# Rebuilding the opening of a two-layer language-model tower: gathers, norms and the first scan steps

## The chip, the cores and the metric

The kernel runs on one core of one Trainium2 chip. The metric is the device time of one execution in microseconds (us). The core's engines are TensorE (PE, with its weight loads as PEld), VectorE (DVE), ScalarE (ACT), GpSimd (POOL) and SyncE (SP, which only issues transfers here). All matmuls are in fp32, of which one shows as two records in the trace.

## What is computed

2048 tokens (16 tiles of 128) run through two layers, each of a mixer and a mixture of experts. The part that matters here is the first mixer and what stands ahead of it:

```python
emb = tok_table[token_ids] + seg_table[segment_ids] + pos_table   # D = 192, two segments
h = (emb - mean) * rsqrt(var + 1e-5) * gamma + beta
x = layernorm(h)                       # the mixer's input and its residual
hn = x * rsqrt(mean(x*x) + 1e-6) * w_norm1
z = (hn @ W_in.T) * sigmoid(hn @ W_gate.T)          # 384 channels
dt_in, Bm, Cm = split(z @ W_xproj.T)                # 96, 16, 16
dt = softplus(dt_in @ W_dt.T + b_dt)
h_t = exp(dt * A) * h_(t-1) + dt * z * Bm           # a scan per channel and state, 128 steps
y = (h_t . Cm) + D_skip * z
```

Then the mixer's output projection, an RMS norm and a gated MLP, the first experts, attention and the second experts follow; none of them is edited.

## The kernel before

The tokens are worked in four chunks of four tiles (512 tokens). The rows of a chunk enter TensorE transposed: `nr` (normalized rows) is turned into `xTF`, then come three gate blocks, three z blocks, the low projection `xd`, three dt blocks and the two blocks for B and C. The order on every engine is written out by hand, and engines meet at semaphores.

**The scan loop.** A chunk has 24 pairs (96 in all). For pair k TensorE spreads u = dt * z over the states (`spread_u`), VectorE multiplies by B (line 1800) and scans (line 1805, 128 x 1024), ScalarE has made the decay factors with Exp out of `raw` (`decay`, line 834), GpSimd weighs the states with C (`weigh_hidden`, line 577), and TensorE sums them (`sum_states`). `raw` holds dt broadcast over 16 states: SP stores dt to HBM in 12 transfers a chunk (`store_dt`) and loads it back with a broadcast (`spread_dt`). Buffers for `dec`, `hid` and `raw` are three deep. Between pairs every engine does pieces of the next chunk's entry and of the last chunk's exit (`work_at`), and TensorE fills gaps with idle matmuls (`keep_busy`).

**The opening.** GpSimd gathers rows of the token table and of the segment table, tile by tile in turn, for chunks 0 and 1 before it does anything else; it adds segment and position rows (lines 451, 457: `embed_sum`, `embed_pos`), VectorE normalizes (`embed_norm`, lines 1572 to 1586), GpSimd multiplies by gamma and adds beta (lines 462, 467), and VectorE normalizes again and takes the RMS root (`embed_rows`). Chunk 1 runs the same way while TensorE does chunk 0's projections. Softplus is |v| and relu(v) by ScalarE for all three blocks, Exp and Ln over 1536 columns, and three sums on GpSimd (`add_steps`) with three products u (`scale_z`). Only then does SP store dt and load it back for the first pair.

Rows of chunks 2 and 3 are gathered, summed and scaled in pieces between chunk 0's pairs on GpSimd: for each chunk two root chains (`embed_root` "h" and "x", some 17 small instructions each on 4 columns) and a third like them for the RMS (`embed_rms`); ScalarE applies them (`embed_apply`). VectorE takes the statistics in `tile_moments`.

The twelve weights of the first layer count on one semaphore `s_wa`, which TensorE waits for before the first gate.

## Time and profile before

| | us |
|---|---|
| median of three runs | 1622.62 |
| lowest and highest run | 1616.92, 1623.18 |
| the profiled execution, its time | 1612.07 |
| its span, first to last instruction | 1610.3 |

The profile is of one execution. Busy time over the span was PE 82%, DVE 48%, ACT 35% and POOL 33%, but these are means over stages with different limits. The mean granted TensorE clock was 0.883 of full speed. In the rows, "idle before <-" names how long the engine did nothing ahead of that instruction and who released it.

### The profile page before, as it was taken

The numbers are of one execution on the slowest core, as the hardware profiler recorded it, in microseconds if no ns is written. First come the engines' busy times: TensorE is split into PE (matmuls) and PEld (weight loads), VectorE is DVE, ScalarE is ACT, GpSimd is POOL, SyncE is SP. The second block draws the span as 40 slices with busy tenths as digits, with TensorE's granted clock in tenths as the row PEclk, the third lists the DMA queues.
The fourth block names the chain that finished last, engine by engine and source line by source line (L and its number), as shares of the span: only waits on it lengthen the run. The fifth ranks groups of instructions, "written<-read, shape, count | busy, mean of one in ns | idle before, by whom it ended". The sixth has DMA issues, their size and how long they took to land.

```text
span 1610.3 us, 21680 instructions
## 1 busy us (share of the span) xinstructions
PE 1328.1 (82%) x6312; PEld 838.6 (52%) x6313; DVE 779.0 (48%) x1503; ACT 556.5 (35%) x943; POOL 537.2 (33%) x564
## 2 busy tenths in 40 slices
PE   0548799999999874699996678998989889999992
PEld 0223343353354463599996364574756755555551
DVE  1376688778687854111111644537345432333333
ACT  0355366867745310133222221504315011222220
POOL 6358788677776562011111000000000160112111
PEclk9957898999899885799998668788897799999996
DMA  5155264454453114899995000000000243545423
GB/s 136 20 131 126 58 167 115 123 132 114 124 123 94 51 60 115 244 284 279 275 272 177 27 0 1 1 0 0 0 1 1 84 136 104 168 134 163 155 82 130
DMA packets 69700, 177.33 MB, mean 110 GB/s; under 512 B 9952, under 2 KB 34272, under 8 KB 69440
## 3 DMA queue, kind: packets, MB, share of 16 engines
q1 hardware_dynamic: 41216, 137.01, 29.6%
q10 hardware_dynamic: 19584, 21.33, 4.8%
q0 software_dynamic: 8832, 18.17, 3.7%
q8 instruction: 32, 0.52, 0.1%
q14 instruction: 36, 0.29, 0.1%
HBM read 154.16 MB, written 22.31 MB: 110 GB/s over the span
## 4 chain that ended last, share of the span: by engine, by line
PE 59%; DVE 9%; issue 9%; POOL 7%; POOLq 6%; ACT 3%; DMA 3%; DVEq 2%; ACTq 1%; SPq 1%
PE ps L1042 33%; PE ps L1173 3%; PE ps L1374 3%; PE ps L1474 3%; PE ps L1356 2%; PE ps L1353 2%; POOL ew_in L577 2%; PE ps L1354 2%; PE ps L1187 2%; PE ps L1203 2%; POOLq L682 2%; DVE arena L1805 2%; POOL ew_out L577 1%; PE ps L1364 1%; PE ps L1466 1%
## 5 line engine op out<-in xcount | busy, mean ns | idle before, releaser
L1805 DVE TENSOR_TENSOR_SCAN arena<-arena,ps 128x1024 f32<-128x1024 f32 x96 | 219.5, 2287 | 36.2 <-ACT arena L834 14.6
L677 POOL DMA_INDIRECT token<-arena,ids_i x88 | 84.8, 964 | 409.1 <-DVEq L1966 207.5
L1042 PE MATMUL ps<-xTF,wreg 96*128 96x512 f32 x352 | 197.6, 707 | 3.8 <-ACT arena L955 2.7
L1173 PE MATMUL ps<-arena,pick 32*128 32x512 f32 x384 | 117.9, 702 | 48.1 <-DVE arena L1805 36.4
L531 POOL TENSOR_SCALAR x_all<-row_f 128x4 f32<-128x4 f32 (+2 forms) x5 | 1.2, 243 | 432.0 <-DVEq L1716 432.0
L1800 DVE TENSOR_TENSOR ps<-ps,arena 128x1024 f32<-128x1024 f32 x96 | 116.9, 1217 | 37.8 <-PE ps L1173 36.5
L1042 PE MATMUL ps<-xT,wreg 96*128 96x512 f32 (+3 forms) x296 | 129.0, 583 | 7.5 <-DVEq L2027 5.4
L577 POOL TENSOR_TENSOR ew_in<-arena 128x1024 f32<-128x1024 f32 x48 | 112.5, 2352 | 63.9 <-PE ps L1187 34.5
L1042 PEld LDWEIGHTS ps<-xTF,wreg 96*128 96x128 f32 x352 | 73.7, 223 | 94.7 <-issue 88.8
L577 POOL TENSOR_TENSOR ew_out<-arena 128x1024 f32<-128x1024 f32 x48 | 112.5, 2354 | 27.5 <-PE ps L1187 11.3
L834 ACT ACTIVATE arena<-arena,wreg 128x508 f32<-128x508 f32 x128 | 84.5, 710 | 55.0 <-DVE arena L1805 31.4
L1042 PE MATMUL ps<-arena 96*128 96x128 f32 (+1 forms) x720 | 98.4, 293 | 2.9 <-issue 2.9
L1042 PEld LDWEIGHTS ps<-arena 96*128 96x128 f32 (+1 forms) x720 | 94.5, 191 | 4.6 <-issue 4.6
L1042 PEld LDWEIGHTS ps<-xT,wreg 96*128 96x128 f32 (+1 forms) x296 | 56.9, 202 | 74.9 <-issue 58.9
L1042 PE MATMUL ps<-wreg,arena 128*128 128x192 f32 x480 | 90.0, 344 | 6.1 <-DVE arena L2012 5.4
L1042 PEld LDWEIGHTS ps<-wreg,arena 128*128 128x128 f32 x480 | 85.3, 203 | 8.5 <-issue 6.2
L1957 DVE TENSOR_TENSOR arena<-arena,ps 128x512 f32<-128x512 f32 x48 | 33.0, 687 | 108.9 <-ACT arena L1005 108.9
L1913 DVE COPY arena<-ps 96x256 f32<-96x256 f32 x40 | 16.8, 421 | 141.4 <-PE ps L1307 138.0
L1173 PEld LDWEIGHTS ps<-arena,pick 32*128 32x128 f32 x384 | 31.3, 199 | 99.0 <-issue 97.7
L955 ACT ACTIVATE arena<-ps 128x512 f32<-128x512 f32 x32 | 19.0, 597 | 182.2 <-PE ps L1042 182.1
L1203 PE MATMUL ps<-cst 128*128 128x256 f32 x272 | 78.8, 426 | 3.7 <-ACT arena L762 3.7
L1203 PEld LDWEIGHTS ps<-cst 128*128 128x128 f32 x272 | 54.1, 210 | 42.4 <-issue 30.8
(264 smaller groups left out, 2336.0 us busy)
## 6 DMA issues: line engine op xcount, KB each, us to landing
arena<-dt SPq DMA_DIRECT2D x64, 512.0 KB, 4.7
ew_in<-dt SPq DMA_DIRECT2D x32, 512.0 KB, 4.5
arena<-in_e_all SPq DMA_DIRECT2D x16, 896.0 KB, 5.4
ew_out<-in_e_out SPq DMA_DIRECT2D x20, 675.0 KB, 6.8
arena<-in_e_out SPq DMA_DIRECT2D x20, 675.0 KB, 7.2
ew_in<-in_e_low ACTq DMA_DIRECT2D x48, 256.0 KB, 2.6
ew_in<-in_e_in SPq DMA_DIRECT2D x20, 576.0 KB, 7.5
arena<-in_e_in SPq DMA_DIRECT2D x20, 576.0 KB, 6.6
```

The source lines that it names most:

```text
L577: pool.tensor_tensor(hc[k % 4].rearrange("p (x t) -> p x t", x=2), hid[k % 3].rearrange("p (x t) -> p x t", x=2), Ct[c % 2].rearrange("p ( ...
L677: pool.indirect_dma_start(token_rows[m], bass.IndirectOffsetOnAxis(ids_i[k][:, 0:1], 0), yb[k], None)\
L682: pool.drain().then_inc(s_ybf[k], 1)
L834: act.activation(o[:, :, 1:P], t[:, :, 1:P], ACT.Exp, scale=neg_a[:, j:j + 1]).then_inc(s_dec, 1)
L1042: last = pe.matmul(o, lhs, rhs, start=(n == 0), stop=(n == len(pairs) - 1))
L1173: last = pe.matmul(ps[:, U_BANK[k % 2] + x, :], pick[r, K_U + i * P:K_U + (i + 1) * P], uT[c % 2][r, g, :], start=True, stop=True)
L1203: pe.matmul(ps[:, b, 0:2 * P], ident, cst[:, 0:2 * P], start=True, stop=True)
L1374: last = pe.matmul(ps[:, 5 + 2 * k, 0:D], midT1[k][:, f * P:(f + 1) * P], arena[:, ds(at + EW + EXP_IN + f * D, D)], start=(f == 0), stop= ...
L1474: last = pe.matmul(ps[:, 1, h * (HD + 1):(h + 1) * (HD + 1)], pT[t % 2][:, h, :], vr[:, t, h, :], start=True, stop=True)
L1800: ve.tensor_tensor(bx, bx, Bt[c % 2].rearrange("p (a t) -> p a t", a=1).broadcast_to((P, 2, CN)), ALU.mult)
L1805: ve.tensor_tensor_scan(hid[k % 3], dec[k % 3], bx.rearrange("p x t -> p (x t)"), 0.0, ALU.mult, ALU.add)\
L1957: ve.tensor_tensor(mid1[k], mid1[k], ps[:, 2 * k + 1, :], ALU.mult).then_inc(s_mid1, 1)
```

## The change

- Only token rows are gathered, tiles 0 and 1, then 2 and 3, then chunk by chunk, all of them ahead of the scan loop. The two segment rows come as one broadcast load. VectorE makes their difference and adds the first one to the position rows; ScalarE writes difference * segment id for tiles 4 to 15 into `x_rows`, VectorE adds the whole base for tiles 0 to 3.
- VectorE does chunk 0's embedding alone (`first_rows`): both norms, gamma and beta, with four 192-wide instructions a step. Since the second norm's RMS follows from its variance, one root chain on 8 columns gives both factors (`embed_roots` on GpSimd for the later chunks). ScalarE scales rows for TensorE straight from `h_rows`.
- GpSimd does the sums and position rows of all of chunks 1 to 3 before the scan loop.
- Small loads are issued by ScalarE too; five weights come first on `s_wa`, the seven others count on `s_wb`, which TensorE waits for at pair 26.
- Chunk 0's softplus goes by groups: relu and the sums on VectorE, Ln a group at a time; Exp's table is loaded ahead by a one-column Exp.
- Pairs 0 to 2 get dt spread by TensorE into PSUM (`edec`), and ScalarE's decay reads it there; pairs 3 on go through HBM as before.
- TensorE runs `warm` matmuls at three places of the opening.

```diff
             def spread_dt(k):
                 c, g, i, half = place(k)
-                if k % 8 == 0:
+                if k % 8 == 0 or k == 3:
                     sp.wait_ge(s_dtw[g], 64 * (c + 1))
-                if k >= 3:
+                if k >= 6:
                     sp.wait_ge(s_dec, 2 * (k - 2))
...
-            for g in range(DG):
+            for g in range(2):
                 store_dt(0, g)
+            for k in range(3, 6):
+                spread_dt(k)
+            store_dt(0, 2)
...
-            def embed_rms(c):
-                pool.tensor_tensor(pt, e_rstd[:, :], e_rstd[:, :], ALU.mult)
...
-                root(x_rms[:, c * CT:(c + 1) * CT], pt, RMS_EPS)
-                pool.sem_inc(s_rms, 1)
+            def embed_roots(c):
+                pool.wait_ge(s_mom, moments_done(f"x{c}"))
+                scale, shift = xs[:, c - 1, 0:2 * CT], xs[:, c - 1, 2 * CT:4 * CT]
+                root(scale, mve[:, :, 1], LN_EPS, both=True)
+                for x in range(2):
+                    mine = slice(x * CT, (x + 1) * CT)
+                    pool.tensor_tensor(shift[:, mine], mve[:, :, 0], scale[:, mine], ALU.mult)
                 pool.drain()
+                pool.tensor_scalar(shift, shift, -1.0, None, ALU.mult)
+                pool.drain().then_inc(s_ready, 1)
...
-            embed(0)
-            embed(1)
+            embed((0, 1), s_emb[0])
+            embed((2, 3), s_emb[3])
+            embed(range(CT, 2 * CT), s_emb[1])
...
+            embed(range(2 * CT, 3 * CT), s_emb[2])
+            pool.wait_ge(s_seg, 2)
+            pool.wait_ge(s_emb[1], CT * 16)
             embed_sum(1)
             embed_pos(1)
+            pool.wait_ge(s_fn, 1)
+            embed(range(3 * CT, 4 * CT), s_emb[3])
+            embed_root("h1")
+            pool.wait_ge(s_emb[2], CT * 16)
+            embed_sum(2)
             pool.wait_ge(s_fn, 2)
             embed_gamma(1)
             embed_beta(1)
-            for g in range(DG):
-                add_steps(0, g)
-            for g in range(DG):
-                scale_z(0, g)
+            embed_pos(2)
+            pool.wait_ge(s_emb[3], (2 + CT) * 16)
+            embed_sum(3)
+            embed_pos(3)
+            embed_roots(1)
...
+            act.wait_ge(s_seg, 1)
+            for t in range(CT, B):
+                act.activation(x_rows[:, t, :], seg_d, ACT.Copy, scale=seg_f[:, t:t + 1])
...
+                    if k < 3:
+                        bank = filled("edec", 0, 2 * k + x)
+                        t = ps[:, bank, :].rearrange("p (b t) -> p b t", b=CT)
+                        act.activation(o[:, :, 1:P], t[:, :, 1:P], ACT.Exp, scale=neg_a[:, j:j + 1])
...
+            for g in range(DG):
+                enter_gate(0, g)
+            embed_apply(1)
+            act.wait_ge(s_ready, 1)
+            act.activation(xs[:, 2, 0:1], cst[:, C_ID:C_ID + 1], ACT.Exp)
+            enter_low(0, 0)
+            for g in range(DG):
+                act.wait_ge(s_uf, g + 1)
+                act.activation(tA[:, g, :], ps[:, g, :], ACT.Abs, bias=col[:, V_BDT + g:V_BDT + g + 1]).then_inc(s_sp, 1)
+            act.drain()
+            act.activation(tA, tA, ACT.Exp, scale=-1.0)
+            act.drain()
+            for g in range(DG):
+                act.activation(tA[:, g, :], tA[:, g, :], ACT.Ln, bias=1.0)
+                act.drain().then_inc(s_sp, 1)
...
+            warm(8)
+            pe.wait_ge(s_fn, 1)
+            warm(8)
             enter_turn(0, 0)
             enter_turn(0, 1)
-            pe.wait_ge(s_wa, 12 * 16)
+            pe.wait_ge(s_wa, 5 * 16)
...
+            warm(8)
+            pe.wait_ge(s_dt, 1)
+            for h in range(6):
+                _, g, i, half = place(h // 2)
+                r = slice(64 * half + 32 * (h % 2), 64 * half + 32 * (h % 2) + 32)
+                b = seat("edec", 0, h)
+                pe.matmul(ps[:, b, :], pick[r, K_U + i * P:K_U + (i + 1) * P], dtT[r, g, :], start=True, stop=True)\
+                  .then_inc(s_wfull[b], 1)
+                if h == 1:
+                    spread_u(0)
+                if h == 3:
+                    spread_u(1)
...
+            def first_rows():
+                rows = h_rows[:, 0:CT, :]
+                for landed, j in ((s_emb[0], 0), (s_emb[3], 2)):
+                    ve.wait_ge(landed, 2 * 16)
+                    ve.tensor_tensor(rows[:, j:j + 2, :], rows[:, j:j + 2, :], emb_add[:, j:j + 2, :], ALU.add)
...
+                rstd(yy[:, 0:CT], CT, LN_EPS, False)
+                ve.sem_inc(s_fn, 1)
+                for j in range(CT):
+                    ve.scalar_tensor_tensor(out=rows[:, j, :], in0=rows[:, j, :], scalar=mv[:, j, 0:1], in1=row[:, R_GAM:R_GAM + D],
+                                            op0=ALU.subtract, op1=ALU.mult)
...
+                moments(rows, CT)
+                ve.tensor_scalar(vv[:, 0:CT], mv[:, 0:CT, 1], LN_EPS, None, ALU.add)
+                ve.tensor_scalar(vv[:, CT:2 * CT], mv[:, 0:CT, 1], 1.0 + RMS_EPS, LN_EPS * RMS_EPS, ALU.mult, ALU.add)
+                inverse_root(yy[:, :], 2 * CT)
+                for j in range(CT):
+                    ve.tensor_scalar(nr[:, j, :], rows[:, j, :], mv[:, j, 0:1], yy[:, CT + j:CT + j + 1], ALU.subtract, ALU.mult)
+                ve.drain().then_inc(s_hn, 1)
...
+            def first_sums(g):
+                ve.wait_ge(s_sp, DG + g + 1)
+                ve.tensor_tensor(dtT[:, g, :], dtT[:, g, :], tA[:, g, :], ALU.add)
+                ve.drain().then_inc(s_dt, 1)
+                ve.tensor_tensor(uT[0][:, g, :], dtT[:, g, :], zT[0][:, g, :], ALU.mult).then_inc(s_u, 1)
...
-            embed_norm(1, 1)
-            embed_rows(1, 1)
+            first_steps()
+            ve.wait_ge(s_femb, 1)
+            whole_moments(1)
+            for g in range(DG):
+                first_sums(g)
             for k in range(NCH * PAIRS):
```

Inside the scan loop the gathers and sums of chunks 2 and 3 are gone; `embed_roots(2)` stands at pair 10 of chunk 0, `embed_roots(3)` at pair 2 of chunk 1, and `embed_root` "h2" and "h3", gamma, beta and the applications stay near their old pairs.

## Rows read from the trace of the kernel before

**Rows 1.** Stages: us, busy of PE, PEld, DVE, ACT, POOL, clock, DMA, GB/s.
```profile
99.69:223.54 123.85, 101.10 (x345) 43.65 (x346) 87.28 (x73) 64.12 (x95) 99.69 (x116) 0.81 0.47 117
223.54:331.34 107.80, 100.94 (x368) 40.03 (x368) 85.75 (x64) 78.60 (x110) 84.42 (x91) 0.92 0.50 132
444.86:1610.30 1165.44, 993.05 (x5124) 697.65 (x5122) 484.18 (x1160) 310.60 (x592) 226.78 (x242) 0.88 0.36 109
```

**Rows 2.** Timelines of PE, ACT, SP and DVE, from first operand to first scan.
```profile
51.76 1.92 PE L1072 MATMUL ps<-cst,nr 128*96 128x128 f32 x8 [51.76 <-ACTq L722]
54.58 13.99 PE L1042 MATMUL ps<-xTF,wreg 96*128 96x512 f32 x24 [0.90 <-ACTq L727]
...
63.46 0.60 ACT L731 ACTIVATE arena<-ps 128x512 f32<-128x512 f32 x1 [1.12 <-PE ps L1042]
72.35 0.60 ACT L741 ACTIVATE xTF<-ps 128x512 f32<-128x512 f32 x1 [8.29 <-PE ps L1042]
79.14 1.48 ACT L755 ACTIVATE arena<-arena 128x1536 f32<-128x1536 f32 x1
80.68 1.28 ACT L757 ACT_TABLE_LOAD   x1
...
84.89 7.68 SPq L381 DMA_DIRECT2D dt<-arena  x12
...
99.69 2.29 DVE L1805 TENSOR_TENSOR_SCAN arena<-arena,ps 128x1024 f32<-128x1024 f32 x1 [2.80 <-ACT arena L834]
```

**Rows 3.** POOL's timeline, opening: start, us, line, shape, idle before.
```profile
3.29 1.12 POOL L440 DMA_INDIRECT h_rows<-in_tok_tab,tok_i  x1 [2.87 <-DMA seg_i<-in_seg]
22.22 0.95 POOL L442 DMA_INDIRECT x_all<-in_seg_tab,seg_i  x1 [0.30 <-issue]
26.94 1.80 POOL L457 TENSOR_TENSOR h_rows<-h_rows,pos 128x768 f32<-128x768 f32 x1 [1.74 <-issue]
```

**Rows 4.** Timeline of DVE in the opening, first chunk's norms.
```profile
28.82 1.14 DVE L1572 BATCH_NORM_STATS2 st<-h_rows 128x6 f32<-128x192 f32 x4 [20.55 <-POOLq L458]
33.45 1.25 DVE L1586 TENSOR_SCALAR h_rows<-h_rows,mv,yy 128x192 f32<-128x192 f32 x4
38.62 1.14 DVE L1572 BATCH_NORM_STATS2 st<-h_rows 128x6 f32<-128x192 f32 x4 [3.93 <-POOLq L468]
```

**Rows 5.** POOL's groups, 99 to 224 us: count, busy, mean ns, idle before.
```profile
L577 POOL TENSOR_TENSOR ew_in<-arena 128x1024 f32<-128x1024 f32 x12 | 28.2, 2354 | 12.0 <-DVE arena L1805 10.5 <-issue 0.7 <-PE ps L1187 0.6
L457 POOL TENSOR_TENSOR h_rows<-h_rows,pos 128x768 f32<-128x768 f32 x2 | 3.6, 1800 | 0.0
```

**Rows 6.** Timeline of POOL: first and last instruction of one root chain.
```profile
112.98 0.22 POOL L474 TENSOR_SCALAR p_work<-mve 128x4 f32<-128x4 f32 x1
118.57 0.23 POOL L492 TENSOR_SCALAR e_shift<-p_work 128x4 f32<-128x4 f32 x1 [0.16 <-issue]
```

**Rows 7.** Timeline of DVE in chunk 0, instructions that waited long.
```profile
113.42 1.23 DVE L1800 TENSOR_TENSOR ps<-ps,arena 128x1024 f32<-128x1024 f32 x1 [1.38 <-PE ps L1173]
137.49 1.14 DVE L1625 BATCH_NORM_STATS2 st<-h_rows 128x6 f32<-128x192 f32 x4 [5.87 <-POOLq L468]
180.85 1.14 DVE L1625 BATCH_NORM_STATS2 st<-h_rows 128x6 f32<-128x192 f32 x4 [5.61 <-POOLq L458]
196.51 1.23 DVE L1800 TENSOR_TENSOR ps<-ps,arena 128x1024 f32<-128x1024 f32 x1 [3.19 <-PE ps L1173]
203.97 2.29 DVE L1805 TENSOR_TENSOR_SCAN arena<-arena,ps 128x1024 f32<-128x1024 f32 x1 [2.68 <-ACT arena L834]
```

**Rows 8.** DMA issues between 5.9 and 7 us: the third gather, us to landing.
```profile
h_rows<-in_tok_tab,tok_i POOLq DMA_INDIRECT x1, 7.8
```

**Rows 9.** DVE beside POOL: timelines near 88 us; the scan's line in chunk 0.
```profile
88.03 3.98 DVE L1586 TENSOR_SCALAR x_all<-h_rows,mv,yy 128x192 f32<-128x192 f32 x4
...
87.87 3.73 POOL L552 TENSOR_TENSOR arena<-arena 128x512 f32<-128x512 f32 x3 [0.18 <-issue]
...
L1805 DVE TENSOR_TENSOR_SCAN arena<-arena,ps x25: 2285/2287/2287, 99.7 to 223.5; 128x1024 f32<-128x1024 f32 x25
```

More of the change, by code:

```diff
@@ L329, in _ @@
                 sp.dma_start(dst, src).then_inc(s_wa, 16)
+            for dst, src in second:
+                sp.dma_start(dst, src).then_inc(s_wb, 16)
             def clear_gaps(m, ne):
@@ L436, in _, with embed @@
         def _(pool):
[L437 to L439 removed]
+            pool.wait_ge(s_idx, 16)
+            def embed(tiles, landed):
+                for t in tiles:
                     pool.indirect_dma_start(h_rows[:, t, :], None, tok_tab, bass.IndirectOffsetOnAxis(tok_i[:, t:t + 1], 0))\
[L441 to L443 removed]
+                        .then_inc(landed, 16)
             def spread_row(ap, n):
@@ L468, in embed_beta, with root @@
                 pool.drain().then_inc(s_femb, 1)
-            pv, ph, py, pt = [w[:, 0:CT] for w in p_work]
-            def root(out, var, eps):
-                pool.tensor_scalar(pv, var, eps, None, ALU.add)
+            pt = p_work[3][:, 0:CT]
+            def root(out, var, eps, both=False):
+                pv, ph, py, pt = [w[:, 0:2 * CT if both else CT] for w in p_work]
+                pool.tensor_scalar(pv[:, 0:CT], var, eps, None, ALU.add)
+                if both:
+                    pool.tensor_scalar(pv[:, CT:2 * CT], var, 1.0 + RMS_EPS, LN_EPS * RMS_EPS, ALU.mult, ALU.add)
                 pool.drain()
@@ L848, in work @@
                     jobs[what](c, x)
-            enter_scale(0)
-            for job, _ in opening[:12]:
-                if job[0] != "ez":
-                    work(job)
-            enter_softplus()
-            for job, _ in opening[12:]:
-                work(job)
+            for k in range(2):
+                enter_turn(0, k)
+            for g in range(DG):
[13 more added lines that the diff above has]
+                act.drain().then_inc(s_sp, 1)
             for k in range(3):
@@ L1617, in embed_rows @@
+            def first_rows():
[3 more added lines that the diff above has]
+                    ve.tensor_tensor(rows[:, j:j + 2, :], rows[:, j:j + 2, :], emb_add[:, j:j + 2, :], ALU.add)
+                    ve.drain()
+                    for t in (j, j + 1):
+                        ve.bn_stats(st[:, t, :], rows[:, t, :])
                 ve.drain()
-                ve.tensor_tensor(mv[:, 0:m, 1], tt[:, 0:m], mv[:, 0:m, 1], ALU.mult)
+                for j in range(CT):
+                    ve.bn_aggr(mv[:, j, :], st[:, j, :])
@@ new lines, in first_rows @@
+                for j in range(CT):
+                    ve.scalar_tensor_tensor(out=rows[:, j, :], in0=rows[:, j, :], scalar=yy[:, j:j + 1], in1=row[:, R_BET:R_BET + D],
+                                            op0=ALU.mult, op1=ALU.add)
+                ve.drain()
+                moments(rows, CT)
+                ve.tensor_scalar(vv[:, 0:CT], mv[:, 0:CT, 1], LN_EPS, None, ALU.add)
+                ve.tensor_scalar(vv[:, CT:2 * CT], mv[:, 0:CT, 1], 1.0 + RMS_EPS, LN_EPS * RMS_EPS, ALU.mult, ALU.add)
```

241 lines of the change are left out of this document (125 added, 116 removed).

## The prediction

> **What bounds the kernel now.** I read the page first, then a cut of the span into stages, then the timeline of each engine through the first 125 us, then the waits and the grouped instructions of the first scan chunk. The stage cut [rows 1] says where to look: the rest after 444.86 is 1165 us of TensorE work that the diff does not touch, so only what lies before 331 us can move. Of that the first scan starts at 99.69 [rows 2], and this prologue is one chain with nobody busy. GpSimd issues 16 gathers, token and segment rows in turn, every (22.22 - 3.29)/15 = 1.26 us [rows 3]; only behind the last does it add the first chunk's rows, and VectorE sits idle 20.55 us for that [rows 4]. VectorE and GpSimd then hand the chunk to and fro until TensorE gets its first operand at 51.76 [rows 2]. From there to the first scan it is one dependent chain: gates, projection, softplus on ScalarE, three sums on GpSimd, a store to HBM and a broadcast load back, decay, scan.
>
> In chunk 0 (99.69 to 223.54) the reader should see that GpSimd is the bound: 99.69 us busy of 123.85 [rows 1], and between its small instructions it also spends issue time. Its list there is 24 weighings of 2.354 [rows 5] and about 0.1 of handover (58.8), four 768-wide passes for sums and four for gamma and beta at 1.8, with the drain about 1.9 (15.2), three root chains of 118.57 + 0.23 - 112.98 = 5.8 [rows 6], with the handover 6.0, and the embed RMS chain like them (24), eight gathers at 1.26 (10.1), and nine 512-wide passes, which I estimate at 2/3 of a 768-wide one and with the drain 1.4 (12.6). That is 120.7 of 123.85. VectorE alone would need 24 times a product of 1.23 and a scan of 2.29 [rows 2, 7], 84.5; of its 39 us of waiting the long ones are for rows that GpSimd is late with (5.87 and 5.61 [rows 7]). Chunk 1 has TensorE at 100.94 of 107.80 [rows 1] and is bound there, GpSimd at 84.
>
> **The change: to TensorE's first operand.** The tokens' gathers go alone, tiles 0 and 1, then 2 and 3. I leave the first at 3.29 (one index load fewer to wait for is under a microsecond). The fourth is issued at 3.29 + 3 x 1.26 = 7.1 and lands 7.8 later, the latency of a gather amid the weight load [rows 8], at 14.9. What waits beside it is covered: the segment difference, the base rows and ScalarE's twelve row copies need only the small loads and end by about 12; uncovered they would cost some 3. VectorE now does the chunk alone: add 0.6; statistics and root 33.45 - 28.82 = 4.63 [rows 4], less 0.57 because half the statistics run earlier, so the mean and root are ready at 19.6; gamma and beta as two sets of four 192-wide instructions, 1.35 each with the drain, by the four of 1.25; statistics 1.7; one root for both norms, 3.2 (the 4.63 less the statistics, plus a second column group); scaling 1.35. Sum 8.95, end at 28.5. The move of work brings one conflict: GpSimd starts chunk 1's two passes as soon as tile 7 lands (about 3.29 + 7 x 1.26 + 7.8 = 19.9), just in front of VectorE's gamma. Such VectorE instructions stop while GpSimd runs a pass: four that take 1.25 took 3.98 beside passes of 3.73 [rows 4, 9]. So I add 2 x 1.8 = 3.6. The first operand comes at 32, against 51.76: **-19.7**. Bounds: 28.5 with no conflict, 35.6 with the conflict twice.
>
> **From the operand to the first scan.** Up to the projection's eviction nothing changes: 72.35 + 0.6 - 51.76 = 21.2. The warm-up matmuls stand in front of the wait for the operand. Without them the 24 gate and z records take 13.99, while the late ones come at 0.60 + 1.12 = 1.72 per four [rows 2], that is 10.3 in all: 3.7 is lost to the lower of the two clocks, 1.2 GHz against 2.4. The second warm-up ends about 26 and TensorE then idles 6 us, so I take that loss as still there; the bound is 0 to 3.7 back. (The Trainium skill, "TensorE: Matmul & The Clock Gate", section "HAM oscillation — how this bites in real kernels", says that an idle gap returns TensorE to the lower clock. By it the warm-up buys nothing here either, and only a shorter gap would bring the 3.7 back.)
>
> Then softplus. Today 80.68 - 72.35 = 8.33 runs from the eviction to the end of Exp, of which 0.6 is the eviction, 1.28 a table load and 1.48 Exp [rows 2], so 4.9 is six activations and their wait. Relu goes to VectorE and leaves three, paced by three step matmuls of 0.86 (two records each, at 1.72 per four), and the first one's start and the last Abs: 3.7. Exp's table is loaded ahead, behind the gates. So 21.2 + 3.7 + 1.5 = 26.4; Ln's load 1.28 and the first group's Ln 0.7 (a third of the whole, with the drain) give 28.4. (The Trainium skill, "ScalarE: Activation LUTs", section "Table sets: the hidden batching unit", says that one set holds exp and ln together, so that a switch between them needs no load. The trace differs: 80.68 is a load between them. By that rule the sum would be 1.3 us smaller.) VectorE's three sums and three products, six 512-wide instructions of about 0.65 (half the 1.23 of a 1024-wide one), make 3.9, then the pair's product 1.23 and gaps: the scan would start at 34 after the operand. Beside it ScalarE ends Ln at 29.9, reloads Exp's table (1.28) and decays from PSUM (1.6), 32.8: not the bound. GpSimd's root chain for chunk 1 runs over the six VectorE instructions; I add 0.5. 34.5 against 47.93: **-13.4**. What goes is the wait through HBM: 12 stores began at 84.89 [rows 2], and the scan waited until 99.69. Those stores and the loads of pairs 3 to 5 are still issued on SP, now behind each other: eight stores at 7.68/12 = 0.64 from 30 on, the load of pair 3 at 35, landed by 41; pair 3 needs it at 34.5 + 3 x 3.5 = 45. Covered by 4; if not, it shows as a wait of ScalarE for a load. The operation that no row shows, the edec matmul into PSUM and an Exp that reads PSUM, I bound between 0 and 2 by the spread of u and the decay that do exist.
>
> First scan at 32 + 34.5 = 66.5, **-33.2**.
>
> **Chunk 0.** Out of GpSimd's list go eight gathers (10.1), four passes for sums (7.6), and one of two root chains of x2 (6.0 twice becomes about 6.9): 22.8. 120.7 becomes 97.9. This is not all gained, as other waits stay: pair 3's product starts at 113.42 where 99.69 + 3 x 3.5 would be 110.2, since TensorE waits in order for the next chunk's operand, 3.2; the softplus of chunk 1 costs 3.19 and 2.68 [rows 7]; small ones 2. With three sets of statistics of 1.6 VectorE's own chain is 84.5 + 4.8 + 11 = 100. Two chains of 98 and 100 that do not line up: I take 103, bounds 98 and 112. **-21**. Order matters nowhere else: the scan itself does not stretch beside GpSimd (2285 to 2287 ns in all 25 [rows 9]), so more overlap costs VectorE nothing there. In chunk 1 another double root becomes one (5.1 of GpSimd); TensorE is the bound, I take half, **-2.5**.
>
> **Sum.** -33.2 - 21 - 2.5 = -56.7. The profiled execution took 1612.07 (span 1610.3 and 1.8 around it): 1555.4. The median of the three runs is 1622.62, 10.5 above that execution, and I carry this over: 1566.
>
> **The rivals.** (a) The bound of chunk 0 is passed on rather than removed: TensorE, in order between spreading and the next chunk's jobs, and ScalarE's queue keep it near 115. For it: TensorE is 101 of 124 busy and its granted clock there is only 0.81. Against: 39 us of VectorE's waits name GpSimd as the longest. -33.2 - 9 - 0 gives 1580. (b) More: no conflict on the first operand (3.6), the clock stays up (3.7), chunk 0 at GpSimd's sum (5): 1554. (c) ScalarE's apply of chunk 1 stands before the projection's eviction, and waits for GpSimd's root, itself behind four gathers and VectorE's statistics. By my times the root is ready 10.5 after the operand and the eviction due at 20.6; it decides from a delay of 10. Were GpSimd held by VectorE as long as it holds VectorE, and the operand late too, half the opening is lost: 1600. (d) On the other side: the granted clock of what follows falls. The rest has 993 us of TensorE at 0.88 [rows 1]; to eat 56.7 and 8 more it must be granted 0.88/(1 + 65/993) = 0.826. For it: the clock does follow gaps in TensorE's work, by stages. Against: no instruction there changes. (e) Nothing seen: within 8 us of before, if gathers land as late as the old chain did and GpSimd stays the bound.
>
> **How the numbers follow.** Forecast 0.62, (a) 0.15, (b) 0.14, (c) 0.04, (d) 0.03, (e) 0.02. The three runs spread 6.3 us, 0.4%, so 0.5% (8 us) is about what can be told from no change. The forecast's own range, from the bounds of the operand (-3.5, +3.6), the unknown Exp (2) and chunk 0 (-5, +9), is 1556 to 1580; taking in most of (a) and (b) it is 1549 to 1587. Faster 0.94 from the forecast and (a) to (c), with 0.01 off for their far ends; same 0.03; slower 0.03.
>
> **What would show it.** In the changed profile: first transpose near 32 and not 51.8; gamma instructions of VectorE longer than 0.31 us each beside GpSimd's passes at about 20; no ScalarE wait for a load before the first scan, which starts near 66; one table load between Exp and Ln; GpSimd about 80 us busy in a chunk 0 of some 103 us; the fourth pair late by 3 to 4 us still. I am wrong if chunk 0 keeps its 124, if the operand comes after 36, or if the stages after chunk 1 differ in length by more than a few us.

## The result and the profile after

| | before | changed |
|---|---|---|
| median, runs taken side by side | 1619.77 us (4 runs) | 1567.78 us (4 runs) |
| lowest and highest run | 1614.47, 1623.18 | 1559.44, 1577.83 |
| the profiled execution | 1612.07 | 1577.83 |

The ratio is 0.966, with a 95% interval of 0.9606 to 0.9713. The forecast was 1566. Of the changed kernel the profiled execution is the slowest of four, that of before lies below all its runs, so the two profiles differ by 34 us where the medians differ by 52. Two executions in the later comparisons ran in a slower state (1578.73 of "orders, no warm-up", 7098.48 of before), and the medians there are given without them. The page of the changed kernel begins so:

```profile
span 1575.8 us, 21711 instructions
PE 1349.1 (86%) x6372; PEld 860.4 (55%) x6373; DVE 774.3 (49%) x1468; ACT 562.1 (36%) x957; POOL 512.1 (33%) x544
```

The stage cut of the changed kernel has the columns of [rows 1]. Its five stretches are chunks 0 to 3, from first scan to first scan (chunk 3 to its last scan), and the rest:

```profile
62.65:167.65 105.00, 92.97 (x356) 40.93 (x358) 86.85 (x72) 65.37 (x98) 84.03 (x99) 0.92 0.51 133
167.65:273.25 105.60, 98.02 (x363) 40.30 (x363) 85.55 (x64) 78.97 (x110) 81.41 (x76) 0.94 0.53 134
273.25:391.54 118.29, 111.75 (x424) 47.75 (x423) 86.32 (x65) 82.68 (x117) 81.18 (x75) 0.91 0.43 114
391.54:508.88 117.34, 109.17 (x460) 57.28 (x458) 93.09 (x98) 53.73 (x86) 72.51 (x82) 0.93 0.35 88
508.88:1575.80 1066.92, 894.53 (x4665) 650.50 (x4664) 390.09 (x1063) 256.84 (x506) 154.50 (x160) 0.87 0.37 109
```

Against [rows 1], the first scan starts 37.0 earlier, chunk 0 is 18.8 shorter and chunk 1 is 2.2 shorter. GpSimd is 84.0 us busy in chunk 0 instead of 99.7. Chunks 2 and 3, which took 113.52 and 116.41 before, are 4.8 and 0.9 longer. So the last scan starts 52.4 earlier, at 508.88 instead of 561.27. The rest is 17.9 longer in this execution (1066.92 against 1049.03); the section on the forecast says why that is not counted.

The opening is read on the engines' timelines, against [rows 2] and [rows 4]. TensorE gets its first operand at 29.25 instead of 51.76, and the second group of warm-up matmuls (18.66) ends 4.63 before it:

```profile
18.66 5.95 PE L1233 MATMUL ps<-cst 128*128 128x256 f32 x16 [4.64 <-DVEq L1627]
29.25 1.94 PE L1098 MATMUL ps<-cst,nr 128*96 128x128 f32 x8 [4.63 <-DVEq L1697]
32.09 12.91 PE L1068 MATMUL ps<-xTF,wreg 96*128 96x512 f32 x24 [0.90 <-ACTq L734]
```

VectorE makes the chunk's rows. Of its two steps for gamma and beta (18.71 and 20.19) one is stretched; statistics follow. The first scan is at 62.65, and 78.36 is the product of the fourth pair (pair 3), late by 4.74:

```profile
18.71 1.41 DVE L1684 SCALAR_TENSOR_TENSOR h_rows<-h_rows,mv,row 128x192 f32<-128x192 f32 x4
20.19 2.67 DVE L1688 SCALAR_TENSOR_TENSOR h_rows<-h_rows,yy,row 128x192 f32<-128x192 f32 x4
22.93 1.14 DVE L1631 BATCH_NORM_STATS2 st<-h_rows 128x6 f32<-128x192 f32 x4
...
62.65 2.29 DVE L1909 TENSOR_TENSOR_SCAN arena<-arena,ps 128x1024 f32<-128x1024 f32 x1
...
78.36 1.23 DVE L1904 TENSOR_TENSOR ps<-ps,arena 128x1024 f32<-128x1024 f32 x1 [4.74 <-PE ps L1199]
```

GpSimd's two passes over chunk 1's rows lie beside them:

```profile
19.88 1.77 POOL L456 TENSOR_TENSOR h_rows<-h_rows,x_all 128x768 f32<-128x768 f32 x1 [1.49 <-DMA h_rows<-in_tok_tab,tok_i]
22.98 1.81 POOL L462 TENSOR_TENSOR h_rows<-h_rows,pos 128x768 f32<-128x768 f32 x1 [1.33 <-issue]
```

On ScalarE the softplus ends without the trip through HBM. The first decay reads PSUM at 59.42; the fourth pair's decay (69.00) waits 4.23 for its load, and behind it in the same queue stands the scaling of chunk 1's rows for TensorE (70.23):

```profile
53.12 1.48 ACT L876 ACTIVATE arena<-arena 128x1536 f32<-128x1536 f32 x1
54.66 1.28 ACT L879 ACT_TABLE_LOAD   x1
55.95 2.09 ACT L879 ACTIVATE arena<-arena 128x512 f32<-128x512 f32 x3
58.13 1.28 ACT L842 ACT_TABLE_LOAD   x1
59.42 0.68 ACT L842 ACTIVATE arena<-ps,wreg 128x508 f32<-128x508 f32 x1
...
69.00 1.33 ACT L848 ACTIVATE arena<-arena,wreg 128x508 f32<-128x508 f32 x2 [4.23 <-DMA arena<-dt]
70.23 1.84 ACT L728 ACTIVATE nr<-h_rows,xs 128x192 f32<-128x192 f32 x4
```

SP issues eight stores, then that load at 63.07:

```profile
57.84 5.18 SPq L384 DMA_DIRECT2D dt<-arena  x8
63.07 1.25 SPq L394 DMA_DIRECT2D arena<-dt  x2
```

### The profile page after: what moved, and what is told of

Its sections match the earlier page's. It is cut to its first block, busy times and chain, and to the rows that moved or that the text cites. A ratio compares the mean times of both kernels' runs of the same rounds, so it can differ in the third digit from the quotient of the medians.

```text
span 1575.8 us, 21711 instructions
## 1 busy us (share of the span) xinstructions
PE 1349.1 (86%) x6372; PEld 860.4 (55%) x6373; DVE 774.3 (49%) x1468; ACT 562.1 (36%) x957; POOL 512.1 (33%) x544
## 4 chain that ended last, share of the span: by engine, by line
PE 65%; DVE 10%; issue 5%; DMA 5%; ACT 3%; DVEq 3%; POOLq 2%; POOL 2%; ACTq 2%; SPq 1%
PE ps L1068 35%; PE ps L1428 4%; PE ps L1199 3%; PE ps L1528 3%; PE ps L1410 3%; PE ps L1407 3%; PE ps L1408 2%; DVE arena L1909 2%; DMA arena<-sorted 2%; PE ps L1229 2%; PE ps L1213 2%; PE ps L1418 2%; PE ps L1520 1%; DMA arena<-dt 1%; PE ps L1063 1%
## 5 line engine op out<-in xcount | busy, mean ns | idle before, releaser
L1068 PE MATMUL ps<-xTF,wreg 96*128 96x512 f32 x352 | 193.4, 694 | 3.8 <-ACT arena L981 2.8
L1068 PE MATMUL ps<-xT,wreg 96*128 96x512 f32 (+3 forms) x296 | 134.1, 601 | 7.5 <-DVEq L2138 5.4
L588 POOL TENSOR_TENSOR ew_in<-arena 128x1024 f32<-128x1024 f32 x48 | 112.5, 2355 | 57.2 <-PE ps L1213 40.8
L1199 PE MATMUL ps<-arena,pick 32*128 32x512 f32 x384 | 114.7, 669 | 15.3 <-DVE arena L1909 14.9
L981 ACT ACTIVATE arena<-ps 128x512 f32<-128x512 f32 x32 | 19.0, 597 | 182.0 <-PE ps L1068 181.9
L1031 ACT ACTIVATE arena<-ps 128x512 f32<-128x512 f32 x48 | 28.7, 597 | 128.5 <-PE ps L1411 128.5
```

The costliest lines, as they stand in the source:

```text
L588: pool.tensor_tensor(hc[k % 4].rearrange("p (x t) -> p x t", x=2), hid[k % 3].rearrange("p (x t) -> p x t", x=2), Ct[c % 2].rearrange("p ( ...
L1068: last = pe.matmul(o, lhs, rhs, start=(n == 0), stop=(n == len(pairs) - 1))
L1199: last = pe.matmul(ps[:, U_BANK[k % 2] + x, :], pick[r, K_U + i * P:K_U + (i + 1) * P], uT[c % 2][r, g, :], start=True, stop=True)
```

## The experiments

Times in the traces: "operand" is the start of TensorE's first transpose, "scan 0" and "scan 48" are the first scans of chunks 0 and 2, "last scan" is that of pair 95. The table has the two traces shown so far and all twelve further runs, two of which repeat a kernel. Seven of the twelve are a single execution of their kernel (before again, through HBM, no warm-up, GpSimd later, two chains, each order alone); they are read by their traces.

| kernel | operand | scan 0 | chunk 0 | chunk 1 | scan 48 | chunk 2 | last scan | rest |
|---|---|---|---|---|---|---|---|---|
| before | 51.76 | 99.69 | 123.8 | 107.8 | 331.34 | 113.5 | 561.27 | 1049.0 |
| before, again | 52.28 | 100.2 | 125.4 | 103.0 | 328.61 | 113.4 | 561.08 | 1052.6 |
| changed | 29.25 | 62.65 | 105.0 | 105.6 | 273.25 | 118.3 | 508.88 | 1066.9 |
| changed, again | 29.31 | 63.64 | 103.4 | 108.1 | 275.14 | 118.3 | 510.80 | 1063.1 |
| work in the loop | 30.07 | 64.41 | 117.0 | 104.7 | 286.17 | 118.5 | 522.05 | 1069.4 |
| both orders | 29.84 | 64.15 | 98.0 | 103.2 | 265.36 | 118.3 | 501.05 | 1056.0 |
| through HBM | 29.66 | 73.90 | 102.5 | 101.0 | 277.39 | 118.4 | 513.19 | 1056.7 |
| no warm-up | 29.90 | 63.68 | 104.2 | 102.5 | 270.36 | 118.3 | 506.03 | 1055.4 |
| GpSimd later | 27.61 | 64.40 | 104.1 | 107.9 | 276.42 | 118.3 | 512.11 | 1061.1 |
| two chains | 30.19 | 64.46 | 111.4 | 119.5 | 295.30 | 114.0 | 525.71 | 1059.3 |
| orders, no warm-up | 29.92 | 64.78 | 97.7 | 103.7 | 266.20 | 118.1 | 501.49 | 1057.4 |
| split chain | 29.62 | 64.06 | 102.5 | 101.0 | 267.58 | 115.2 | 500.21 | 1055.2 |
| first order alone | 29.61 | 63.43 | 100.0 | 103.6 | 267.02 | 113.7 | 496.12 | 1062.6 |
| second order alone | 30.82 | 64.96 | 101.2 | 112.5 | 278.69 | 113.9 | 508.80 | 1056.9 |

**The two kernels again.** No edit.

> The changed kernel once more, nothing edited. In its first profile the last of the 96 scans starts 52.4 us earlier than before (508.88 for 561.27), but the stretch from there to the end, which the diff does not touch, is 17.9 us longer (1066.9 for 1049.0), most of it in the first experts, where loads moved 232 GB/s for 266. Theory 1, drift: that stretch varies from execution to execution whatever the opening does. Then the stages of the opening repeat (first scan 62.7 within 0.5, chunk 0 105 within 1.5, chunk 1 105.6 within 2), and the stretch behind the last scan comes out anywhere from 1045 to 1070, with before_again in the same range. Theory 2, the change pays there: the stretch is 1062 or more here again and 1052 or less in before_again.

> The kernel before once more, nothing edited, for a second profile of it. Theory 1 (drift): first scan 99.7 within 0.5, chunk 0 123.9 within 1.5, the stretch from the last scan to the end anywhere from 1045 to 1070. Theory 2 (the change lengthens the experts' stage): the stretch stays at 1052 or less.

The changed kernel took 1575.07 against 1625.46 beside it (ratio 0.9682, 0.9633 to 0.9731), the one further run of before 1615.61. The changed kernel's stages up to scan 48 repeat to 1.0, 1.6 and 2.5, more loosely than was expected. Chunk 2 repeats to 0.1 in each kernel, and so its 4.8 is no scatter; what it is comes below. The rest came at 1063.1 for the changed kernel and at 1052.6 for before, which by these two traces alone is nearer to theory 2; the medians, in the section on the forecast, speak against it.

**Gathers and sums back in the scan loop.** Chunk 3's four gathers and the four passes for the sums of chunks 2 and 3 go back between chunk 0's pairs. VectorE's statistics that follow them move to the next pair and wait for them:

```diff
-            embed(range(3 * CT, 4 * CT), s_emb[3])
             embed_root("h1")
-            pool.wait_ge(s_emb[2], CT * 16)
-            embed_sum(2)
...
+                        if n == 0:
+                            pool.wait_ge(s_emb[2], CT * 16)
+                            embed_sum(2)
+                        if n == 1:
+                            embed_pos(2)
+                        if n in (3, 4):
+                            embed((3 * CT + n - 3,), s_emb[3])
...
+                        if n == 12:
+                            pool.wait_ge(s_emb[3], (2 + CT) * 16)
+                            embed_sum(3)
+                        if n == 13:
+                            embed_pos(3)
```

> Undoes one part of the change: the four gathers of chunk 3 and the four sum passes of chunks 2 and 3 are put back between chunk 0's pairs on GpSimd, at the places they had; the statistics wait for them as before. Theory of the prediction (GpSimd's list bounds chunk 0): the list grows by 4 x 1.26 + 4 x 1.9 = 12.6 us, and chunk 0 goes from 105 to 115 to 119; the first scan stays at 62.7 within 1. Rival (chunk 0 is no longer bound there, so its price is lower): 105 to 110.

Chunk 0 took 117.0, and the median 1585.02 (ratio 0.9734, 0.9668 to 0.9799). So 12.6 us of GpSimd's list (by the prediction's prices 4 x 1.26 and 4 x 1.9) cost 12.0 to 13.6: what is added to GpSimd's work in chunk 0 is paid about one for one. In the timeline of VectorE the two longest waits of the chunk now name GpSimd:

```profile
130.38 2.29 DVE L1918 TENSOR_TENSOR_SCAN arena<-arena,ps 128x1024 f32<-128x1024 f32 x1 [8.15 <-POOL ew_out L588]
138.63 1.14 DVE L1728 BATCH_NORM_STATS2 st<-h_rows 128x6 f32<-128x192 f32 x4 [5.96 <-POOLq L463]
```

The longest such wait in chunk 0 of the changed kernel is 1.41:

```profile
140.82 2.29 DVE L1909 TENSOR_TENSOR_SCAN arena<-arena,ps 128x1024 f32<-128x1024 f32 x1 [1.41 <-POOL ew_out L588]
```

The first scan came 0.8 to 1.8 later than in the changed kernel, where 1 at most was expected.

**Two root chains instead of one.**

```diff
-                root(scale, mve[:, :, 1], LN_EPS, both=True)
+                root(scale[:, 0:CT], mve[:, :, 1], LN_EPS)
+                pool.tensor_scalar(xv[:, :], mve[:, :, 1], 1.0 + RMS_EPS, None, ALU.mult)
+                pool.drain()
+                root(scale[:, CT:2 * CT], xv[:, :], LN_EPS * RMS_EPS)
```

> The two factors of the later chunks' norms are made by two root chains on 4 columns instead of one on 8. One chain is about 5 to 6 of GpSimd's time; one more of them stands in chunk 0 (one more in chunk 1, one ahead of the scan). If GpSimd's list still sets chunk 0, it takes 108 to 111 instead of 103.4 to 105.0. Rival: GpSimd is no longer the bound there, as TensorE's or VectorE's chain is as long, and chunk 0 stays within 1.5 of 105.

Chunk 0 took 111.4, 6.4 to 8.0 more. It is VectorE that waits, since its next statistics may begin only when the root before them is done. The first of the two waits below is for the chain ahead of the scan loop, the second for the one inside it (0.90 there in the changed kernel):

```profile
73.12 1.14 DVE L1725 BATCH_NORM_STATS2 st<-h_rows 128x6 f32<-128x192 f32 x4 [2.88 <-POOLq L524]
129.28 1.14 DVE L1725 BATCH_NORM_STATS2 st<-h_rows 128x6 f32<-128x192 f32 x4 [6.06 <-POOLq L524]
```

Chunk 1 grew by 11 to 14, about twice what one chain can cost. From pair 26 to 28 it took 21.1 instead of 11.6 to 14.1; TensorE waits 4.4 for ScalarE at its start, and the chunk's granted clock was 0.84 instead of 0.94. The run with the second order alone, below, shows such a wait and the clock behind it. The one execution took 1586.80.

**dt through HBM for all pairs.** Pairs 0 to 2 are stored and loaded as the others are:

```diff
-                    if k < 3:
-                        bank = filled("edec", 0, 2 * k + x)
...
+                    act.wait_ge(s_raw[k % 3], 16 * (k // 3 + 1))
+                    t = raw[k % 3][:, x * CN:(x + 1) * CN].rearrange("p (b t) -> p b t", b=CT)
```

> The first three pairs get dt through HBM again, as all others do; the rest of the change stays. If spreading by TensorE is what removed the wait in front of the first scan, SP issues twelve stores from 57.8 on (12 x 0.64 = 7.7, to 65.5), the first load lands 5.9 later as pair 3's does now, the decay takes 1.3, and the first scan starts near 72.7 instead of 62.7 to 63.6: +9 to +10. GpSimd gets ahead meanwhile, so chunk 0 gives some back and scan 48 starts 4 to 8 later than in the changed kernel. Rival: the opening was won by the gathers and softplus alone, and the loads would have been early enough: first scan +0 to +3.

The first scan came at 73.90, 10.3 to 11.3 later. On SP, ScalarE and VectorE, one line of each, the reader sees the twelve stores, the decay behind its load, and the scan behind the decay:

```profile
58.51 7.68 SPq L384 DMA_DIRECT2D dt<-arena  x12
...
72.54 1.33 ACT L837 ACTIVATE arena<-arena,wreg 128x508 f32<-128x508 f32 x2 [12.46 <-DMA arena<-dt]
...
73.90 2.29 DVE L1890 TENSOR_TENSOR_SCAN arena<-arena,ps 128x1024 f32<-128x1024 f32 x1 [10.67 <-ACT arena L837]
```

At scan 48 only 2.3 to 7.0 of it is left (277.39 against 275.14, 273.25 and the 270.36 of the run without warm-up). The step from pair 2 to pair 3 is 5.7 instead of 6.9 to 8.4, since that load now comes early enough, and chunk 1 was among the shortest. But chunk 0 gives back only 0.9 to 2.5 of it: its end, scan 24, is 8.5 to 9.3 later than in those three. The rest of the difference goes in chunk 1, which took 101.0 here and differs by 2.5 and 4.8 between two traces of one kernel, so this one trace doesn't show what the gain is worth behind chunk 0. The 1571.90 it took doesn't tell it from the changed kernel either.

**No warm-up matmuls.** The three calls of `warm(8)` are left out, and with them TensorE's wait between the first two.

> All three groups of warm-up matmuls are left out. If they buy what the trace shows in the 24 gate and z records (12.91 against 13.99 before) and a little at the first spreads, the 24 records take 13.9 to 14.1 and the first scan starts 1 to 2.5 later than 62.7 to 63.6. Rival 1: they hold the clock for the whole opening, and the first scan starts 4 or more later. Rival 2: they buy nothing, the records stay at 12.9.

The second rival holds. The 24 gate and z records take 12.89 without any warm-up, against 12.91 with it:

```profile
29.90 1.91 PE L1098 MATMUL ps<-cst,nr 128*96 128x128 f32 x8 [29.90 <-DVEq L1693]
32.72 12.89 PE L1068 MATMUL ps<-xTF,wreg 96*128 96x512 f32 x24 [0.90 <-ACTq L734]
```

The first scan is at 63.68, within the 62.65 to 64.96 of the other changed kernels that don't go through HBM. The time was 1563.38, one run. Over the twelve traces of changed kernels the 24 records took 12.9 to 14.0, and the warm-up doesn't sort them: 12.91 and 13.84 in the two of the changed kernel, 12.89 and 13.96 in the two without warm-up, 13.99 before [rows 2].

**GpSimd's first pass later.** It waits until VectorE has scaled chunk 0's rows:

```diff
+            pool.wait_ge(s_hn, 1)
             embed_sum(1)
```

> GpSimd's first pass over chunk 1's rows waits until VectorE has scaled chunk 0's rows for TensorE. If the second of VectorE's two gamma and beta steps is stretched by that pass and by nothing else (2.67 against 1.41 for the first), both take 1.4 and the first operand comes 1.2 to 1.4 earlier, near 28.0. Chunk 1's rows come some 9 later; ScalarE's apply for chunk 1 then stands in front of the projection's eviction only if it starts after 46, and the first scan moves by -1.3 if it doesn't. Rival, the prediction's price: the conflict costs 3.6, operand near 25.7. Rival on the other side: GpSimd's later rows hold ScalarE up and the first scan starts 3 or more later.

The conflict is gone and the operand is 1.6 to 1.7 earlier, at 27.61. The first scan is no earlier, at 64.40, and the one execution took 1575.24. One line each of VectorE, ScalarE and TensorE shows it:

```profile
20.06 1.40 DVE L1689 SCALAR_TENSOR_TENSOR h_rows<-h_rows,yy,row 128x192 f32<-128x192 f32 x4
...
45.50 1.86 ACT L713 ACTIVATE h_rows<-h_rows,e_shift,e_rstd 128x192 f32<-128x192 f32 x4 [6.18 <-POOLq L501]
...
49.52 4.54 PE L1249 MATMUL ps<-xTF,wreg 96*128 96x512 f32 x6 [1.94 <-ACTq L750]
```

ScalarE waits for GpSimd's root, its apply and a table load push the projection's eviction back, TensorE waits 1.94 instead of 0.72, and the six records of the dt blocks take 4.54 instead of 2.84. That is rival (c) of the prediction in small: from operand to first scan it took 36.8 instead of 33.4 and 34.3.

**Two orders changed.** Both, with the change's other parts kept: ScalarE scales chunk 1's rows ahead of the decay of pair 3, and SP issues the loads of pairs 21 to 23 ahead of the stores.

```diff
-                if c + 1 < NCH and n in (21, 22, 23):
-                    store_dt(c + 1, n - 21)
                 if k >= 6:
                     spread_dt(k)
+                if c + 1 < NCH and n in (21, 22, 23):
+                    store_dt(c + 1, n - 21)
...
+                    if k == 0:
+                        enter_scale(1)
                     if k + 3 < NCH * PAIRS:
                         decay(k + 3)
-                    if n == 0 and c + 1 < NCH:
+                    if n == 0 and 0 < c < NCH - 1:
```

> Two orders edited in the changed kernel. ScalarE scales the next chunk's operand before the decay of pair 3 and not behind it, and SP issues the loads of pairs 21 to 23 (45 to 47, 69 to 71) before the stores of the next chunk's dt and not behind them. Theory: chunk 0's remaining waits are orders on ScalarE and SP, no longer GpSimd's list. Then pair 3's product starts at about 74 and not 78.4 (its operand waited behind a decay that waited 4.2 for a load), the wait of 3.3 before pair 21's scan goes, and chunk 0 takes 97 to 100 us and not 105; chunks 1 and 2 lose 0 to 3 each. Rival, GpSimd's list binds again as soon as the others are out of the way: chunk 0 stays above 103. Second rival: the stores come later, so the first loads of the next chunk do, and what chunk 0 gains chunk 1 loses: scan 48 is where it was, at 273 within 2.

> Only the first of the two orders: ScalarE scales chunk 1's rows for TensorE before the decay of pair 3, which waits for a load. Theory: the step from pair 2 to pair 3 takes 3.5 instead of 6.9 to 8.4, the steps 20 to 23 stay as in the changed kernel (15.0 to 15.5 for three), chunk 0 takes 99.5 to 101. Rival: the load itself is late, and pair 3 waits for its own decay: the step stays at 6 or more.

> Only the second order: SP issues the load of each of pairs 21 to 23 of a chunk before the stores of the next chunk's dt. Theory: the steps 20 to 23 take 13 to 13.5 instead of 15.0 to 15.5, the step from pair 2 to 3 stays at 6.9 to 8.4, chunk 0 takes 101 to 103. Rival: the stores are late instead, and the next chunk's first pairs wait: chunk 1 grows by 2 or more.

With both, chunk 0 took 98.0 and the median was 1565.35 (ratio 0.9645, 0.9593 to 0.9698), against 0.9682 for the changed kernel beside it, whose interval overlaps; by the traces the last scan is 7.8 to 9.8 earlier. ScalarE now does the scaling while the load is under way:

```profile
67.59 1.86 ACT L728 ACTIVATE nr<-h_rows,xs 128x192 f32<-128x192 f32 x4 [1.32 <-POOLq L520]
70.20 1.33 ACT L848 ACTIVATE arena<-arena,wreg 128x508 f32<-128x508 f32 x2 [0.74 <-DMA arena<-dt]
```

Each order takes its own wait away (us from scan to scan, out of the traces):

```
pairs           changed  again  both  first alone  second alone
2 to 3             8.4    6.9   3.5       3.5          7.2
20 to 23          15.3   15.3  13.2      15.5         11.4
26 to 28          11.6   14.1  12.4      12.3         17.7
44 to 46          13.9   14.0  10.8      11.3         14.9
```

The two single executions took 1560.71 (first order) and 1567.74 (second). The second order alone has the longest chunk 1 of these, 112.5, which was the rival's sign. Late stores don't explain it: the next chunk's operand starts at 173.95, and at 174.05 in the changed kernel. One line of ScalarE, one of TensorE and four of the window view (columns as in [rows 1]) show the start of its chunk 1:

```profile
170.80 1.33 ACT L848 ACTIVATE arena<-arena,wreg 128x508 f32<-128x508 f32 x2 [2.02 <-DMA arena<-dt]
...
173.95 1.94 PE L1098 MATMUL ps<-cst,nr 128*96 128x128 f32 x8 [4.23 <-ACTq L729]
...
171.00:174.00 3.00, 0.05 (x1) 0.05 (x2) 2.81 (x10) 2.88 (x6) 3.00 (x2) 0.84 1.06 240
174.00:177.00 3.00, 3.00 (x12) 2.66 (x13) 2.86 (x2) 1.58 (x3) 3.00 (x2) 0.50 0.77 172
180.00:183.00 3.00, 3.00 (x5) 1.18 (x4) 2.35 (x2) 0.00 (x0) 0.00 (x0) 0.50 0.57 156
186.00:189.00 3.00, 3.00 (x18) 2.11 (x15) 0.00 (x0) 2.73 (x4) 2.64 (x3) 0.88 0.00 0
```

A decay waits 2.02 for a load, the next operand is queued behind it, TensorE idles 4.23, and then runs at 1.2 GHz for the next 12 us. Pairs 26 to 28 took 17.7 instead of the 11.6 to 14.1 of the changed kernel. The wait alone doesn't set that: in the second trace of the changed kernel TensorE idles 5.23 at this place, runs at a mean clock of 0.52 for 3 us, and is back at 1.00.

**Both orders without warm-up, and with the chains split.** In the second of these GpSimd's two long chains in chunk 0 are cut into four parts, one behind each of four weighings:

```diff
-                        if n == 10:
-                            embed_roots(2)
-                        if n == 14:
-                            embed_root("h3")
+                        if n == 9:
+                            parts = embed_roots_parts(2)
+                        if n in (9, 10, 11, 12):
+                            next(parts, None)
+                        if n == 14:
+                            parts = embed_root_parts("h3")
+                        if n in (14, 15, 16, 17):
+                            next(parts, None)
```

> Both orders of the earlier run (ScalarE's next operand before the decay of pair 3; SP's loads of pairs 21 to 23 before its stores) and no warm-up matmuls. If the orders remove two waits and the warm-up buys nothing, the first scan starts at 63.5 to 65, chunk 0 takes 97 to 99 and scan 48 starts at 262 to 266, 7 to 11 before the changed kernel; the time falls by as much, to 1558 to 1566 at the median. Rival: without the warm-up the clock is lower in the opening and eats 4 or more of it, scan 48 at 269 or later.

> As the run beside it, and GpSimd's two root chains of the middle of chunk 0 are cut into four parts each, one between every two weighings (pairs 9 to 12 and 14 to 17). The sum of GpSimd's list is the same. If what is left of chunk 0's waits there is the burst and not the sum, the 1.1 to 1.4 waits for GpSimd at pairs 14 and 18 and VectorE's 0.9 for the root vanish, and chunk 0 takes 94 to 96 instead of 97 to 99. Rival: GpSimd's sum is the bound, the wait is only moved to other pairs, and chunk 0 stays within 1 of the run beside it.

Medians were 1560.90 of five executions (ratio 0.9623, 0.958 to 0.9666) and 1563.23 (0.9632, 0.9599 to 0.9665); before took 1625.76 beside them. The first is as expected but for 0.2: chunk 0 97.7, scan 48 at 266.20, where 262 to 266 was expected. It beats before clearly and the changed kernel by its trace (the last scan 7.4 to 9.3 earlier), though the intervals of the ratios overlap. The split did harm, and neither theory said how. Chunk 0 grew to 102.5, because VectorE's statistics at pair 13 wait for the end of the chain, which now ends later:

```profile
123.53 1.14 DVE L1764 BATCH_NORM_STATS2 st<-h_rows 128x6 f32<-128x192 f32 x4 [7.12 <-POOLq L542]
```

So what limits chunk 0 there is neither GpSimd's sum alone nor its bursts. It is the date at which VectorE needs the root.

## Why the prediction came out

| step | forecast | changed | again |
|---|---|---|---|
| first operand | 32.0 | 29.25 | 29.31 |
| operand to first scan | 34.5 | 33.4 | 34.3 |
| first scan | 66.5 | 62.65 | 63.64 |
| chunk 0 | 103 | 105.0 | 103.4 |
| chunk 1 (before 107.8, again 103.0) | 105.3 | 105.6 | 108.1 |
| scan 48, against 331.34 | -56.7 | -58.1 | -56.2 |
| chunk 2, against 113.5 | 0 | +4.8 | +4.8 |

**The forecast's mechanism held for the opening.** The opening is one chain, and gathers, root and softplus left it as priced. To scan 48 it was forecast -56.7 and measured -56.2 to -58.1; some of that agreement is of errors that cancel, as the next points say. Forecast and median then differ by 2: the change gained 52.0 instead of 56.7, and before's median in this comparison was 2.9 lower than the 1622.62 that the forecast was carried to.

**First operand: the conflict was mis-sized.** It was priced at two whole passes, 3.6. Measured, it is 2.67 less 1.41, or 1.3: of the second step's four instructions one took 1.68 and the others 0.41. In the run with GpSimd later the step takes 1.40; its other 0.3 are an earlier root and a shorter scaling step. The last instruction of VectorE's first step was running when GpSimd's pass began at 19.88, the second step waited for what was left of that pass, and the next pass (22.98) met statistics, which stayed at 1.14. The Trainium skill, "SBUF — State Buffer", section "Who interferes with whom", calls the ports that the two engines share an exclusive lock, and says that VectorE contends with GpSimd only by an instruction with two SBUF inputs or in a mode that uses both of its ports. The trace agrees in that the steps with two inputs met the pass (2.67 for 1.41) and the statistics with one did not (1.14). Beside the conflict, the root was ready at 18.6 instead of 19.6, and the steps behind it took 0.4 more than priced.

**The 24 records: right, with a scatter that was not seen.** They were left at 13.99, bounds 0 to 3.7 less, and took 12.91 and 13.84. That the warm-up buys nothing was said, and holds. The 1 us between executions is also the difference of the two columns of the table in the step after the operand; what decides it no run here shows.

**Softplus to first scan.** 33.4 and 34.3 against 34.5. The table load between Exp and Ln is there (54.66, 1.28), where the rule of the Trainium skill that the prediction set against it ("ScalarE: Activation LUTs", section "Table sets: the hidden batching unit") would have had none. The trip through HBM is worth 10.3 to 11.3 at the first scan.

**Pair 3's load: this step failed.** The prediction has it issued on time, landed by 41 after the operand, and "covered by 4". It was issued 33.8 after the operand and its decay began at 39.8, as forecast. The date that it was held against, pair 3's scan at 45, was the wrong one: ScalarE came to the decay at 64.77, 35.5 after the operand. And the decay stands ahead of the next operand's scaling on ScalarE, and TensorE works in order behind that, so ScalarE's 4.23 for the load became VectorE's 4.74 at pair 3. The forecast lateness of 3 to 4 us came out (3.4 and 4.9 over a step of 3.5) on the path that was named, TensorE in order behind the operand. That the load makes the operand late was not in the forecast, though ScalarE's timeline of before has the same order in small:

```profile
104.59 1.33 ACT L834 ACTIVATE arena<-arena,wreg 128x508 f32<-128x508 f32 x2 [1.41 <-DMA arena<-dt]
105.83 1.48 ACT L721 ACTIVATE nr<-x_all,x_rms 128x192 f32<-128x192 f32 x4
```

The first order alone removes the lateness (3.5).

**Chunk 0.** 103 forecast, 105.0 and 103.4 measured. That more work for GpSimd makes it longer is shown twice, by work put back (+12.0 to +13.6) and by one more chain (+6.4 to +8.0). That GpSimd's list alone sets it is not: two orders on ScalarE and SP, with the same list, took 5.5 to 7.0 away, and in the first trace VectorE's waits for GpSimd in chunk 0 come to 3.9 in all, beside 4.74 at pair 3 and 4.8 for ScalarE's decays at pairs 21 and 23. The forecast had put 103 by judgement between two chains of 98 and 100 and a bound of 112, so that the number came out this closely is in part luck. The granted clock rose too, from 0.81 to 0.92, and what that alone is worth no run here separates.

**Chunk 1: the term of -2.5 is not shown.** It took 105.6 and 108.1, before 107.8 and 103.0. In the changed kernel the two traces differ at its start, in pairs 26 to 28 (11.6 and 14.1). In before it is the clock: 0.75 from 263 to 283 in the first trace, where the second has 1.00 from 245 to 305.

**Chunk 2: nothing was forecast, and 4.8 came.** A length of the later stages that differs by more than a few us was one of the prediction's own signs of being wrong, so this step missed. The pairs 58 to 60 take 11.5 instead of 8.4, which is 3.2 of it, and the step from pair 69 to 70 takes 8.1 instead of 6.9, also at the lower clock (0.50 from 370 to 379). TensorE's timeline and one window of the changed kernel there:

```profile
320.48 1.95 PE L1068 MATMUL ps<-wr,arena 96*128 96x8 f32 x16
322.29 2.49 PE L1068 MATMUL ps<-xTF,wreg 96*128 96x512 f32 x4
324.71 2.07 PE L1199 MATMUL ps<-arena,pick 32*128 32x512 f32 x4
...
323.25:329.25 6.00, 6.00 (x19) 1.52 (x17) 3.28 (x3) 2.61 (x4) 2.02 (x2) 0.53 0.45 119
```

The same three instructions in the run with the first order alone:

```profile
314.24 1.95 PE L1070 MATMUL ps<-wr,arena 96*128 96x8 f32 x16
316.05 1.96 PE L1070 MATMUL ps<-xTF,wreg 96*128 96x512 f32 x4
317.94 1.13 PE L1201 MATMUL ps<-arena,pick 32*128 32x512 f32 x4
```

The same work in the same order falls to the lower clock in the one and not in the other. Both traces of before and four of those of changed kernels (two chains, split chain, each order alone) are without the fall, the other eight have it; chunk 2 takes 113.4 to 115.2 without and 118.1 to 118.5 with it. No edit of these runs touches the pairs 58 to 60, and in the two traces above TensorE does the same work in the same order there. So no instruction added at this place makes it; what decides it stays open.

**The rest, and rival (d).** The twelve traces of changed kernels have it at 1055 to 1069, the two of before at 1049 and 1053. By this alone the rest would be longer after the change. The medians speak against it: the two profiled executions of before were quick ones (1612.07 and 1615.61, with medians of 1619.77 and 1625.46), that of the changed kernel was the slowest of its four, and the medians fall by 52.0 and 50.4 for the changed kernel, where its last scan starts 52.4 and 50.3 earlier; by 60.1 with both orders (60.0), by 40.4 with the work in the loop (39.0), by 64.9 and 62.5 for the last pair (59.7 and 61.0; last scans against 561.1 to 561.3). What is gained at the last scan arrives at the end, to 5 us. Rival (d), at 8 us slower than before, did not happen.

**The other rivals.** (a) needed chunk 0 near 115, (e) near 124; it took 103 to 105. (b) needed all of three gains, and only the conflict was smaller, by 2.3, with the 24 records 0.2 to 1.1 faster. (c) shows only where GpSimd was held back on purpose, at 2.5 to 3.4 from operand to first scan and not half the opening.

## What to carry to other kernels

When a load is moved, look at what stands behind its waiter on that engine's queue: here the decay that waited cost nothing by itself, and the operand queued behind it cost the next pair 3.4 to 4.9. Time an engine that others wait for by the date at which each of its results is needed, not by its busy sum: adding to GpSimd's list cost one for one, and cutting its bursts apart, with the same sum, lost 5. Compare stages and medians, not two profiled totals: here the totals differed by 34 us, the medians by 52, and the last scans by 52.

## What the hardware showed that was not expected

TensorE's clock can carry a short wait on, and not in proportion: 4.23 us idle were followed by 12 us at 0.50 of full speed, 5.23 by 3 us at 0.52. It also fell to 0.53 in a stretch in which TensorE was busy all the time (6.00 of 6.00, and every 3 us from 311 on alike), shortly behind 16 matmuls of 8 columns, and the pairs there are stretched alike in eight traces of fourteen. And the contention runs both ways: a small GpSimd instruction that takes 0.22 us (33.22) took 0.78 (57.09) beside VectorE's sums of chunk 0's softplus:

```profile
33.22 0.22 POOL L480 TENSOR_SCALAR p_work<-mve 128x4 f32<-128x4 f32 x1 [2.89 <-DVEq L1727]
...
57.09 0.78 POOL L480 TENSOR_SCALAR p_work<-mve 128x4 f32<-128x4 f32 x1 [4.98 <-DVEq L1727]
```
